# Indirect transfers of a graph network kernel: sixteen allowed in flight instead of eight, on four semaphores in turn

**Trace summary.** One profiled execution on the slowest core, in us unless ns is written; L12 is line 12 of the kernel. 1 busy time (PEld: TensorE's weight loads), 2 busy tenths in 40 slices (PEclk: granted clock), 3 DMA queues, 4 the chain that ended last, 5 costly groups with the idle time before them and its releaser, 6 DMA issues. The chain is left out here.

```text
span 3192.6 us, 35999 instructions
## 1 busy us (share of the span) xinstructions
PE 2176.8 (68%) x9610; PEld 1611.4 (50%) x9611; DVE 1712.2 (54%) x4546; ACT 1053.7 (33%) x2867; POOL 2317.1 (73%) x4104
## 2 busy tenths in 40 slices
PE   0283461177777756989999984976667655999930
PEld 0162351044344425878888863554444444777720
DVE  7746897166678873101111043668888883232337
ACT  0121352065555521122222212216566541343310
POOL 2888888578888842887777872878888832888870
PEclk9986555578888866989999996987887776999965
DMA  1110000433333330156666522222222251111101
GB/s 59 18 42 2 6 3 2 173 91 105 105 104 103 103 80 32 52 175 205 192 192 198 154 83 79 57 44 51 50 50 51 52 22 38 19 33 29 20 13 41
DMA packets 173603, 233.48 MB, mean 73 GB/s; under 512 B 59898, under 2 KB 136828, under 8 KB 172412
## 3 DMA queue, kind: packets, MB, share of 16 engines
q0 software_dynamic: 73664, 103.00, 15.0%
q1 hardware_dynamic: 98332, 119.57, 11.9%
q10 hardware_dynamic: 1440, 9.06, 0.7%
HBM read 192.44 MB, written 39.04 MB: 73 GB/s over the span
## 5 line engine op out<-in xcount | busy, mean ns | idle before, releaser
L786 POOL DMA_INDIRECT slots_gnn<-rec_gnn,slot_row_gnn x782 | 785.2, 1004 | 239.0 <-issue 148.6
L2016 POOL DMA_INDIRECT arena<-table,slot_gnn x440 | 465.5, 1058 | 162.1 <-issue 84.1
L1144 POOL DMA_INDIRECT rows_gnn<-support,slot_gnn x416 | 400.9, 964 | 106.4 <-issue 58.4
L1189 PE MATMUL banks<-rows_gnn,one_hot 128*128 128x256 f32 x832 | 312.0, 486 | 222.0 <-DMA rows_gnn<-support,slot_gnn 217.4
L1189 PEld LDWEIGHTS banks<-rows_gnn,one_hot 128*128 128x128 f32 x832 | 159.6, 228 | 352.6 <-DMA rows_gnn<-support,slot_gnn 214.4
L2103 PE MATMUL banks<-weighted,one_hot 128*128 128x260 f32 x880 | 284.1, 481 | 56.5 <-ACT weighted L2078 55.5
L2463 POOL DMA_INDIRECT source_rows<-table_g,source_router x256 | 262.7, 1026 | 51.4 <-issue 42.1
L764 POOL MEMSET idle<- 128x1 bf16 x2044 | 254.7, 125 | 0.8
L2103 PEld LDWEIGHTS banks<-weighted,one_hot 128*128 128x128 f32 x880 | 195.5, 234 | 114.9 <-issue 81.8
L1590 ACT ACTIVATE hidden_private<-banks,b_private 128x256 f32<-128x256 f32 x256 | 121.2, 473 | 362.7 <-PE banks L1558 362.7
L1558 PE MATMUL banks<-slot_xT,w_private 128*128 128x256 f32 x1024 | 229.2, 383 | 1.0 <-DVE slot_xT L1603 1.0
(11 more groups left out here) (492 smaller groups left out, 3808.2 us busy)
## 6 DMA issues: line engine op xcount, KB each, us to landing
w_private<-in_w1p SPq DMA_DIRECT2D x32, 1024.0 KB
w_private<-in_w2p SPq DMA_DIRECT2D x32, 1024.0 KB
slots_gnn<-rec_gnn,slot_row_gnn POOLq DMA_INDIRECT x782
slot_x<-zero_rows ACTq DMA_DIRECT2D x8, 1024.0 KB, 20.6
slot_rows<-slot_x SPq DMA_DIRECT2D x32, 256.0 KB
slot_y<-slot_out SPq DMA_DIRECT2D x32, 256.0 KB
arena<-table,slot_gnn POOLq DMA_INDIRECT x440
rows_gnn<-support,slot_gnn POOLq DMA_INDIRECT x416, 2.8
```

The lines of the kernel that those rows point to most:

```text
L786: pool.indirect_dma_start(e.slots, bass.IndirectOffsetOnAxis(e.rows[:, j:j + 1], 0), e.rec[:, j, :], None)\
L1144: pool.indirect_dma_start(e.rows_in[:, k, :], None, table, bass.IndirectOffsetOnAxis(row, 0))\
L1189: mm = pe.matmul(bank_of(k // per), hot[:, k, :], e.rows_in[:, k, :], start=k % per == 0, stop=k % per == per - 1)
L2016: pool.indirect_dma_start(c.raw[:, t % RAW_RING, :], None, c.table1, bass.IndirectOffsetOnAxis(row, 0))\
```

**Old kernel.**

- median of 3 runs: 3193.21 us
- the profiled execution, its own time: 3194.32 us
- its span, first to last instruction: 3192.6 us
- POOL busy: 2317.1 us (73%)
- PE busy: 2176.8 us (68%)
- DVE busy: 1712.2 us (54%)
- mean granted TensorE clock: 0.816 of full speed

**Computes.**

```
# layer 0: messages along the edges, summed at one end; beside it a linear attention
msgs   = (xn @ W)[dst] * edge_weight[:, None]
x      = x + segment_sum(msgs, src, N) + b + attention0(xn)
x      = x + shared_expert(norm(x)) + two_of_eight_private_experts(norm(x))
# layer 1: messages of two directions, softmax over the edges of a node, four heads
m      = h_fwd[src] * dir[:, 0:1] + h_rev[src] * dir[:, 1:2]
w      = softmax_over_edges_of_dst(leaky_relu(m @ attn))
x      = x + stack_heads(segment_sum(m * w[:, hd:hd+1], dst, N)) + attention1(xn)
# last: a second graph of 32,768 edges (unsorted) gives the gates of four experts
s      = graph_attention(norm(x), router_edges);  x = x + sum_e gate_e(s) * expert_e(norm(x))
```

**Change tried.** A new constant `FLIGHT` = 16 takes the place of `RING` wherever indirect transfers are counted. In both scatters, in `gather_messages` and in the 256 gathers there are four semaphores in turn, still four transfers on each, so that POOL waits for the four that are sixteen back instead of eight back. In the first sum the ring of gathered rows has sixteen tiles, with a semaphore each; the rounds stay at 8 tiles. The counter `used` now starts at 0, and POOL's first wait on it stands ahead of the seventeenth tile, not ahead of the first. Readers of the counts (PE, ACT, DVE) wait on the new ones. Not changed are `fetch_outputs0`, `send_nodes0` and the two transfers of 25. No instruction is added to or taken from a data path, and none changes its place.

```
+FLIGHT = 16
+PARTS_IN_FLIGHT = FLIGHT // HALF
 def scatter_records(...):
-    moved = [... for h in range(2)]
+    moved = [... for h in range(PARTS_IN_FLIGHT)]
-            h, turn = (j - begin) % RING // HALF, (j - begin) // RING
+            h, turn = (j - begin) % FLIGHT // HALF, (j - begin) // FLIGHT
 def gather_rows(...):
-    e.rows_in = c.sb(ctx, f"rows_{e.name}", [P, RING, width])
+    e.rows_in = c.sb(ctx, f"rows_{e.name}", [P, FLIGHT, width])
-            k = t % RING
-            if k % HALF == 0:
-                pool.wait_ge(used, t // HALF + 1)
+            k = t % FLIGHT
+            if t >= FLIGHT and k % HALF == 0:
+                pool.wait_ge(used, (t - FLIGHT) // HALF + 1)
 def sum0_stage(...):   # tensor
-        pe.sem_inc(used, 2)
-                    pe.wait_ge(e.gathered[k], 16 * (i + 1))
-                    mm = pe.matmul(bank_of(k // per), hot[:, k, :], e.rows_in[:, k, :], ...)
+                    row = (i * RING + k) % FLIGHT
+                    pe.wait_ge(e.gathered[row], 16 * ((i * RING + k) // FLIGHT + 1))
+                    mm = pe.matmul(bank_of(k // per), hot[:, k, :], e.rows_in[:, row, :], ...)
 def gather_messages(...):
-            h, turn = t % RING // HALF, t // RING
+            h, turn = t % FLIGHT // HALF, t // FLIGHT
 def sum1_stage(...):   # ACT and DVE alike
-                act.wait_ge(c.rows_in1[h], 16 * HALF * (i + 1))
+                act.wait_ge(c.rows_in1[part_of(i, h)], landed(i, h))
 def attend_stage(...):
-                h, turn = j % RING // HALF, j // RING
+                h, turn = j % FLIGHT // HALF, j // FLIGHT
-            for h in range(2):
-                dve.wait_ge(rows_in[h], 16 * HALF * (hi // RING))
+            for h in range(PARTS_IN_FLIGHT):
+                dve.wait_ge(rows_in[h], 16 * sum(j % FLIGHT // HALF == h for j in range(hi)))
```

More of the change, by code:

```diff
@@ L771, in scatter_records @@
     turns = c.sem(ctx, f"scatter_turns_{e.name}_{begin}")
-    moved = [c.sem(ctx, f"records_moved_{e.name}_{begin}_{h}") for h in range(2)]
+    moved = [c.sem(ctx, f"records_moved_{e.name}_{begin}_{h}") for h in range(PARTS_IN_FLIGHT)]
     @block.gpsimd
@@ L788, in _ @@
             breathe(c, pool)
-        for h in range(2):
-            pool.wait_ge(moved[h], 16 * sum((j - begin) % RING // HALF == h for j in range(begin, end)))
+        for h in range(PARTS_IN_FLIGHT):
+            pool.wait_ge(moved[h], 16 * sum((j - begin) % FLIGHT // HALF == h for j in range(begin, end)))
 def norm_stage(c, block, ctx, name, met_n, first, rows=None):
@@ L1127, in gather_rows @@
 def gather_rows(c, block, ctx, e, table, width, used):
-    e.rows_in = c.sb(ctx, f"rows_{e.name}", [P, RING, width])
+    e.rows_in = c.sb(ctx, f"rows_{e.name}", [P, FLIGHT, width])
     turns = c.sem(ctx, f"gather_turns_{e.name}")
-    e.gathered = [c.sem(ctx, f"gathered_{e.name}_{k}") for k in range(RING)]
+    e.gathered = [c.sem(ctx, f"gathered_{e.name}_{k}") for k in range(FLIGHT)]
     @block.gpsimd
@@ L1187, in _ @@
                 for k in range(HALF * h, HALF * h + HALF):
-                    pe.wait_ge(e.gathered[k], 16 * (i + 1))
-                    mm = pe.matmul(bank_of(k // per), hot[:, k, :], e.rows_in[:, k, :], start=k % per == 0,
+                    row = (i * RING + k) % FLIGHT
+                    pe.wait_ge(e.gathered[row], 16 * ((i * RING + k) // FLIGHT + 1))
+                    mm = pe.matmul(bank_of(k // per), hot[:, k, :], e.rows_in[:, row, :], start=k % per == 0,
                                    stop=k % per == per - 1)
@@ L1204, in prepare @@
         def prepare(i, h):
-            dve.wait_ge(used, 2 * i + h + 1)
+            if i:
+                dve.wait_ge(used, 2 * i + h - 1)
             for k in range(HALF * h, HALF * h + HALF):
@@ L1212, in add_half @@
         def add_half(i, h):
-            dve.wait_ge(used, 2 * (i + 1) + h + 1)
+            dve.wait_ge(used, 2 * i + h + 1)
             for k in range(half_groups):
@@ L1994, in gather_messages @@
     turns = c.sem(ctx, "message_turns")
-    c.rows_in1 = [c.sem(ctx, f"message_rows_in_{h}") for h in range(2)]
+    c.rows_in1 = [c.sem(ctx, f"message_rows_in_{h}") for h in range(PARTS_IN_FLIGHT)]
     c.summed1 = c.sem(ctx, "halves_summed1")
@@ L2049, in sum1_stage @@
     ring_rounds = RAW_RING // RING
+    part_of = lambda i, h: (2 * i + h) % PARTS_IN_FLIGHT
+    landed = lambda i, h: 16 * HALF * ((2 * i + h) // PARTS_IN_FLIGHT + 1)
     slots = lambda i: slice(i % ring_rounds * RING, i % ring_rounds * RING + RING)
@@ L2139, in forward @@
             for h in range(2):
-                dve.wait_ge(c.rows_in1[h], 16 * HALF * (i + 1))
+                dve.wait_ge(c.rows_in1[part_of(i, h)], landed(i, h))
             part = c.raw[:, slots(i), 0:MSG]
@@ L2415, in attend_stage @@
     started = [c.sem(ctx, f"starts_sent_{h}") for h in range(2)]
-    rows_in = [c.sem(ctx, f"source_rows_in_{h}") for h in range(2)]
+    rows_in = [c.sem(ctx, f"source_rows_in_{h}") for h in range(PARTS_IN_FLIGHT)]
     taken = c.sem(ctx, "source_rows_taken")
```

**Predicted.** Where POOL is the bound, it was taken to be bound by issuing, 1.25 us a transfer; 7.3 us (first sum) plus 4.9 us (second scatter and fetch) made 12.2 us, giving 3181.0 us, range 3173 to 3191.

**After the run.** Change in run time: -0.83%.

The changed kernel takes 3167.71 us (median of four runs, 3165.33 to 3171.98); the kernel before, on the same chip, 3194.00 us (four runs, 3189.69 to 3198.11). The ratio is 0.9917, with a 95% interval of 0.9900 to 0.9934: about 26 us (0.8%) faster, more than twice the 12.2 us forecast, and outside the range given. The profiled execution took 3165.33 us, with a span of 3163.6 us.

The account below looks back on a forecast made before the run.

Parts of the forecast that it names:

- "Nothing to gain: 0", first scatter: First scatter, 391 transfers: only 0.6 us of waits on its own transfers, so a gain of 0.
- "the 0.19 of any issue: 0", last graph: Last graph: POOL's 9.0 us in 48 waits on its own transfers are the usual price of issuing; gain 0.
- the prediction's own signs of being wrong: Less PE waiting in first sum's second half without earlier last gather; PE waiting for `w_private`; second sum or last graph changing length.
- The second scatter's 4.9: Second scatter and fetch: fetch starts 14.2 us earlier, DVE's end moves from 1914.1 to 1909.2, gaining 4.9 us; bounds 0 to 4.9.
- the 26.1 forecast: Second scatter: POOL saves 26.1 us of its 31.6 us of waits on its own transfers.
- First sum, 7.3: First sum's start: lead of 10.0 us from eight more tiles, less 2.7 us by which they delay the zeros; 7.3 us.
- Second sum, 0: Second sum: DVE's longest wait is 1.4 us, on PE, none on gathered rows; gain 0.
- The issues of 7 us beside DVE's long operations: Last graph: a 7.18 us issue beside a 6.80 us DVE operation, laid to the shared port; depth leaves 22 us unchanged.
- The first (rate, not depth): Second scatter's waits come from its landing rate under weight loads; only the first sum pays, 3185.9 us; 13%.
- The second: First sum's lead is never made up, PE staying at a slow clock; only the fetch pays, 3188.3 us; 12%.
- The third: First sum and fetch: neither pays, because the zeros and PE's last chunk shift with them; 3193 us; 11%.
- The slower one: Private experts: scatter writes lie among the weights' and lengthen loads; 3218 us at loads 3 us longer; 8%.

Follow-up runs that it names:

- e3: Kernel before with only the second scatter sixteen deep; 3183.5 us, ratio 0.9956.
- e5: Kernel before with both scatters, messages and the 256 gathers eight in flight on four semaphores, two transfers each; 3176.1 us, ratio 0.9939.
- e7: Kernel before with both scatters, messages and the 256 gathers twelve in flight on three semaphores, four transfers each; ratio 0.9935.
- e2: Kernel before with only the first sum's ring at sixteen rows; 3190.6 us, ratio 0.9979.
- e9: Changed kernel with 24 rows in the first sum's ring; 3161.2 us, ratio 0.9894 to the kernel before.
- e10: Changed kernel with 32 rows in the first sum's ring; 3156.4 us, ratio 0.9886 to the kernel before.
- e8: Kernel before with two tiny memsets of half the partitions each in place of one after each transfer by index; 3383.6 us in one run.
- e12: Changed kernel with eight more gathers behind the last fetched row, and a POOL wait for their landing; 3182.4 us in one run.

**Why the prediction was wrong.**

**"Nothing to gain: 0", first scatter, and "the 0.19 of any issue: 0", last graph.** Both steps failed by reading one label. I took every "issue" row as the price of an issue, and 0.6 us as all that the first scatter waited. The view's totals hid three gaps of 1.5 us among hundreds of 0.19; in the last graph two gaps (3.3 us over 0.19) stood on the path. The last column of the view gives them away. Measured: 2.7 and 3.9 us. With these gaps in the sum, the gain forecast would have been up to 4.0 + 3.3 us larger, or the same if they had stayed; I gave no bound at all. The change in the last graph's length was also one of the prediction's own signs of being wrong.

**The second scatter's 4.9.** The removal of the waits, the fetch at 1834.4 (measured 1833.85 with this part alone) and DVE's end at 1909.2 (1909.03) were right. The scatter itself became shorter by 34.7 us (527.3 to 492.6), not by the 26.1 forecast, since its three "issue" gaps went too; this gave nothing more, because the fetch then waits for the private outputs. The step that failed is to take the gain of DVE's end, 1914.1 - 1909.2, for the gain of the stage: DVE had 7.39 us of slack to the next stage, and POOL's unseen tail set the end. When POOL's fetch came earlier, that slack fell to 1.8 us: 4.9 + 7.4 - 1.8 = 10.5, against 10.7 measured. The sign was there to see: 7.39 us of idle time on DVE behind its last add.

**First sum, 7.3.** Right: 7.2. The Trainium skill ("DMA: Bandwidth & Descriptors", section "Issuing engines are not separate DMA queues") was the reason for taking 7.3 and not 10.0, and the release some 3 us later agrees with it. Of the 7.2 us, about 1.2 are lost behind the last gather: from there to the second scatter's first transfer it takes 162.2 us (161.8 to 162.5) with eight rows and 163.4 (162.6 to 163.8) with sixteen.

**Second sum, 0.** Right. Its length differs by 4 to 7 us between executions of either form, which is why the pair of traces (722.1 and 718.7) seems to show a gain. The three gaps of its stream go as well, and give nothing there.

**The issues of 7 us beside DVE's long operations** stayed, as forecast: there are three of them before (7.2 us each) and after (6.9), and the 256 gathers are busy for 261.5 us after, 262.7 before. So they don't go with the depth; that DVE's operation, a TENSOR_TENSOR, ran in a fast mode there, no run shows.

**Slips without effect.** The wait looks five transfers back before and thirteen after, 6.3 and 16.3 us, not four and twelve. The 9.0 us in 48 waits stand in the rows shown above, not in the earlier trace rows.

**The rivals.** The first (rate, not depth) falls with e3, e5 and e7: waits that look 9 us back or more no longer wait. The second falls with e2, e9 and e10. The third falls with e2 and e3, where each part pays. The slower one has nothing for it: PE's last chunk starts 10.1 us earlier (1888.20 to 1878.11), 8.8 of them because the second scatter starts that much earlier. So the private experts in front of it were not held up.

Open is why two semaphores bring the gaps. They count transfers from the start of a stream, 113 and then 112 apart. A mere count per semaphore is not it: with four semaphores each has counted as many ahead of the 226th transfer as each of two ahead of the 114th, and no gap stands there. No view here shows what POOL waits for. Open too is what POOL does in its tail.

**What to carry to other kernels.**

Read the longest of a group of waits, not its mean, and where a gap returns at the same count in every stream of one form, and the change alters that form, let the range hold both cases: the gap stays, the gap goes. Before a stage's end is moved with an engine, check that the next stage starts right behind that engine's last instruction; several us of slack mean that another one, perhaps unseen, arrives last. Where an engine stalls behind a ring, more rows pay back the stall itself, as long as its readers have time to catch up.

**What the runs showed of the hardware.**

- Transfers by index that count on two semaphores in turn stop once ahead of the 114th, 226th and 338th of a stream, by 1.3 to 5.5 us, in each such stream of the seven kernels that have any. With four semaphores of four transfers each no stop is left in five traces; with three semaphores, or with four of two transfers each, single stops of 1.0 to 2.4 us remain. The first sum, with a semaphore for each of eight rows, has one of 0.99 us (e5) and one of 0.88 us (e8) ahead of its 114th, and none there in the other traces.
- Where POOL is the last at a meeting of all engines, the next stage starts 10.4 us (e12) to 11.1 us (five kernels) behind the issue of its last transfer by index, though POOL shows no work in that time. Where DVE is the last, 10.2 us are enough.
- While weights are loaded, a transfer of the second scatter lands at times some 8 us after its issue; a wait that looks 6.3 us back meets this (31.6 us in 29 waits, up to 2.0), one that looks 8.8 us back doesn't (2.3 us in 12, none above 0.2).
- Eight more gathers of 128 rows, issued while the DMA engines were full, delayed the stores of ACT by some 3 us; eight more, issued as those stores ended, by nothing (ACT's release 31.6 to 32.4, 34.9 to 35.4 and 35.3 us behind the first gather).
